# Two heads of relative offsets stored together in four 32-row transfers, and loaded back in one

## The edit

Two neighbouring steps (always an even one and the next) become one unit of storing and loading. SyncE waits until both are in `offs`, then stores them in four transfers: 32 rows x 2 heads x up to 544 columns each (the columns that the shift reads for these rows), where it was two transfers for each head, 64 rows x up to 576 columns. GpSimd loads both heads with one transfer of 128 x 2 x 512, one slot later in its program. The semaphores count pairs: four pairs of them instead of eight. The numbers of places (6 in `offs`, 16 in DRAM, 10 in `bias`) are as before.

```diff
-READ_AFTER = 5
+READ_AFTER = 6
...
-IN_FLIGHT = 8
-PARTS_STORED = 2
+PAIRED = 2
+IN_FLIGHT = 4
+PARTS_STORED = 4
 WRITTEN = 16 * PARTS_STORED
...
+        def landed(step):
+
+            pair = step // PAIRED
+            return pair % IN_FLIGHT, pair // IN_FLIGHT + 1
+
+        TURNS = STEPS // PAIRED // IN_FLIGHT
...
@@ SyncE @@
-                    if there(r, first, last):
-                        i = r % IN_FLIGHT
+                    if r % PAIRED == PAIRED - 1 and there(r, first, last):
+                        written, _ = landed(r)
 
                         sp.wait_ge(r_copied, STEPS * b + r + 1)
-                        turns = (r - RD_SLOTS) // IN_FLIGHT + 1
-                        need(sp, bias_loaded[i], 16 * (STEPS // IN_FLIGHT * b + turns), STEPS // IN_FLIGHT * least + turns)
+                        place, turns = landed(r - RD_SLOTS)
+                        need(sp, bias_loaded[place], 16 * (TURNS * b + turns), TURNS * least + turns)
+                        to = offset_dram[(r - 1) % RD_SLOTS:r % RD_SLOTS + 1].rearrange("a (p n) -> p a n", p=P)
+                        at = (STEPS * b + r - 1) % R_SLOTS
                         for part in range(PARTS_STORED):
                             size = P // PARTS_STORED
                             rows = slice(part * size, (part + 1) * size)
                             columns = slice(P - rows.stop, P - rows.stop + moved(r // H) + size)
-                            sp.dma_start(offset_dram[r % RD_SLOTS].rearrange("(p n) -> p n", p=P)[rows, columns],
-                                         offs[rows, (STEPS * b + r) % R_SLOTS, columns]).then_inc(r_written[i], 16)
+                            sp.dma_start(to[rows, :, columns], offs[rows, at:at + PAIRED, columns]).then_inc(r_written[written], 16)
...
@@ GpSimd @@
-                    if there(load, first, last):
-                        i = load % IN_FLIGHT
-                        need(pool, bias_loaded[i], 16 * (STEPS // IN_FLIGHT * b + load // IN_FLIGHT), STEPS // IN_FLIGHT * least + load // IN_FLIGHT)
-                        pool.wait_ge(r_written[i], WRITTEN * (STEPS // IN_FLIGHT * b + load // IN_FLIGHT + 1))
-
-                        need(pool, t_psum, STEPS * b + load - BIAS_SLOTS + 1, STEPS * least + load - BIAS_SLOTS + 1)
-                        pool.dma_start(bias[:, (STEPS * b + load) % BIAS_SLOTS, 0:moved(load // H)],
+                    if load % PAIRED == 0 and there(load, first, last):
+                        place, turns = landed(load)
+                        need(pool, bias_loaded[place], 16 * (TURNS * b + turns - 1), TURNS * least + turns - 1)
+                        pool.wait_ge(r_written[place], WRITTEN * (TURNS * b + turns))
+
+                        freed = load + PAIRED - BIAS_SLOTS
+                        need(pool, t_psum, STEPS * b + freed, STEPS * least + freed)
+                        at = (STEPS * b + load) % BIAS_SLOTS
+                        pool.dma_start(bias[:, at:at + PAIRED, 0:moved(load // H)],
                                        bass.AP(offset_dram.tensor, offset_dram.offset + load % RD_SLOTS * P * RW + P - 1,
-                                               [[RW - 1, P], [1, moved(load // H)]])).then_inc(bias_loaded[i], 16)
+                                               [[RW - 1, P], [P * RW, PAIRED], [1, moved(load // H)]])).then_inc(bias_loaded[place], 16)
...
@@ ScalarE, ahead of its copy into offs @@
                         before = r - R_SLOTS
-                        turns = before // IN_FLIGHT + 1
-                        need(act, r_written[before % IN_FLIGHT], WRITTEN * (STEPS // IN_FLIGHT * b + turns), STEPS // IN_FLIGHT * least + turns)
+                        written, turns = landed(before)
+                        need(act, r_written[written], WRITTEN * (TURNS * b + turns), TURNS * least + turns)
...
```

More of the change, by code:

```diff
@@ L560, in start_last_loads @@
             for done in r_written:
-                sp.wait_ge(done, WRITTEN * B * STEPS // IN_FLIGHT)
+                sp.wait_ge(done, WRITTEN * B * TURNS)
             sp.dma_start(last.wo_t, io["wo_attn"]).then_inc(last.wo_loaded, 16)
@@ L696, in body @@
                     if there(s, first, last):
-                        i = s % IN_FLIGHT
+                        loaded, turns = landed(s)
                         dve.wait_ge(s_psum, STEPS * b + s + 1)
-                        dve.wait_ge(bias_loaded[i], 16 * (STEPS // IN_FLIGHT * b + s // IN_FLIGHT + 1))
+                        dve.wait_ge(bias_loaded[loaded], 16 * (TURNS * b + turns))
                         nc.vector.memset(carrier[:, s % 2:s % 2 + 1], 0.0)
```

## What the kernel has to compute

```python
def _L0_attn_ref(x, Wq, bq, Wk, bk, Wv, bv, Wo, bo, relative_k, relative_v):
    # B = 16, L = 512, D = 256; 16 heads of dk = 16; MAX_LEN = 256
    ...
    rel_pos = jnp.arange(L)[None, :] - jnp.arange(L)[:, None] + (MAX_LEN - 1)
    rel_k = relative_k[rel_pos]
    rel_v = relative_v[rel_pos]
    scale = 1.0 / np.sqrt(dk).astype(np.float32)
    scores = jnp.einsum('bhld,bhrd->bhlr', Q, K) * scale
    scores = scores + jnp.einsum('bhld,lrd->bhlr', Q, rel_k)
    attn = jax.nn.softmax(scores, axis=-1)
    out = jnp.einsum('bhlr,bhrd->bhld', attn, V)
    out = out + jnp.einsum('bhlr,lrd->bhld', attn, rel_v)
    ...
```

## Baseline

| what | value |
|---|---|
| time, median of 3 executions | 444.75 us (441.01 to 448.22) |
| profiled execution: its own time, its span | 441.24 us, 439.5 us |
| TensorE matmuls busy, whole span | 390.3 us (89%) |
| VectorE, ScalarE, GpSimd busy | 305.1, 263.3, 137.2 us |
| DMA moved | 90.38 MB, mean 206 GB/s |
| 180 to 200 us: PE, DVE, ACT busy; DMA share; moved | 18.72, 14.20, 15.49 us; 0.95; 287 GB/s |
| 220 to 240 us: PE, DVE, ACT busy; DMA share; moved | 17.97, 12.97, 12.61 us; 0.96; 303 GB/s |
| granted TensorE clock in these two stretches | 1.00, 0.83 |

### One profiled run, no edit

The page is one execution under the profiler, slowest core; times in us unless marked ns, Lnnn a source line. Parts: engine busy times, 40 slices in busy tenths (PEclk is TensorE's granted clock), DMA queues, the critical chain, the costliest instruction groups (busy, mean ns, idle before and its releaser), DMA issues. The chain is left out here.

```text
span 439.5 us, 12540 instructions; the slowest of 8 cores (432.5 to 439.5 us)
## 1 busy us (share of the span) xinstructions
PE 390.3 (89%) x4863; PEld 285.6 (65%) x4863; DVE 305.1 (69%) x784; ACT 263.3 (60%) x573; POOL 137.2 (31%) x193
## 2 busy tenths in 40 slices
PE   6887878899999999987989999999949979889897
PEld 6764554656667766755657767766648635467796
DVE  4752488557777887866758788876224999985882
ACT  4455689756777978876757778842025136564630
POOL 4433122213123313222233222220019507642440
PEclk9896795589999999999879999999988989999999
DMA  7967889999999999999999988965921000000002
GB/s 205 313 213 187 251 254 272 300 281 292 301 298 279 348 279 288 272 296 269 339 298 289 304 273 304 310 200 140 340 90 36 0 0 1 1 1 1 0 1 97
DMA packets 45612, 90.38 MB, mean 206 GB/s; under 512 B 9008, under 2 KB 21424, under 8 KB 45296
## 3 DMA queue, kind: packets, MB, share of 16 engines
q1 hardware_dynamic: 35536, 57.32, 38.9%
q0 software_dynamic: 10016, 32.25, 27.3%
HBM read 49.69 MB, written 39.58 MB: 203 GB/s over the span
## 5 line engine op out<-in xcount | busy, mean ns | idle before, releaser
L657 POOL DMA_DIRECT2D bias<-offset_scratch x128 | 68.8, 538 | 194.1 <-DMA offset_scratch<-offs 160.8
L703 DVE CUSTOM_DVE_ANT_0 bias<-ap_s,bias 128x512 f32<-128x512 f32 x128 | 87.9, 687 | 38.8 <-issue 32.9
L803 ACT ACTIVATE bias<-bias,a_low 128x512 f32<-128x512 f32 x128 | 92.4, 722 | 31.0 <-DVE a_low L703 30.2
L721 DVE COPY probs_turned<-ap_t 128x512 f32<-128x512 f32 x128 | 87.9, 687 | 1.8 <-PE ap_t L877 1.8
L940 PEld LDWEIGHTS ap_rel<-probs_turned,rel_w 128*64 128x64 f32 x1792 | 64.0, 141 | 32.8 <-issue 24.2
L857 PE MATMUL ap_r<-table,q_st 64*128 64x320 f32 (+2 forms) x192 | 72.8, 429 | 11.4 <-ACT offs L784 9.2
L940 PE MATMUL ap_rel<-probs_turned,rel_w 128*64 128x64 f32 x1792 | 80.5, 233 | 2.3 <-DVE a_picked L742 1.1
L868 PE MATMUL ap_s<-k_st,q_st 64*128 64x512 f32 x128 | 68.7, 537 | 4.7 <-DVE a_low L703 4.7
L877 PEld LDWEIGHTS ap_t<-identity,bias 64*128 64x128 f32 x1024 | 58.4, 147 | 22.1 <-issue 20.3
L877 PE MATMUL ap_t<-identity,bias 64*128 64x64 f32 x1024 | 63.6, 238 | 5.8 <-DVE probs_turned L721 4.1
L786 ACT ACTIVATE offs<-ap_r 128x640 f32<-128x640 f32 x64 | 44.7, 698 | 20.1 <-PE ap_r L857 19.6
(11 more groups left out here) (179 smaller groups left out, 613.0 us busy)
## 6 DMA issues: line engine op xcount, KB each, us to landing
offset_scratch<-offs SPq DMA_DIRECT2D x192, 144.0 KB, 5.5
bias<-offset_scratch POOLq DMA_DIRECT2D x96, 256.0 KB, 6.3
offset_scratch<-offs SPq DMA_DIRECT2D x64, 112.0 KB, 4.4
bias<-offset_scratch POOLq DMA_DIRECT2D x32, 192.0 KB, 4.8
rel_w<-in_table_v SPq DMA_DIRECT2D x8, 640.0 KB, 14.4
q_st<-q_scratch SPq DMA_DIRECT2D x16, 128.0 KB, 7.6
k_st<-k_scratch SPq DMA_DIRECT2D x16, 128.0 KB, 5.8
probs_t<-in_w SPq DMA_DIRECT2D x2, 1024.0 KB, 11.1
```

The costliest lines, as they stand in the source:

```text
L657: pool.dma_start(bias[:, (STEPS * b + load) % BIAS_SLOTS, 0:moved(load // H)], bass.AP(offset_dram.tensor, offset_dram.offset + load % RD_ ...
L703: nc.vector.tensor_tensor_reduce(out=bias[:, place], in0=ps_s[:], in1=bias[:, place], scale=1.0, scalar=NEG, op0=ALU.add, op1=ALU.min, acc ...
L721: nc.vector.tensor_copy(probs_t[:, lb % 2, :, h].rearrange("p c (a l) -> p c a l", a=2), turned_halves.rearrange("p a c l -> p c a l")).th ...
L803: nc.scalar.activation(bias[:, place], bias[:, place], ACT.Exp, bias=low[:, place:place + 1], scale=-1.0, accum_out=sums[:, lb, h:h + 1]). ...
```

## Timing with the edit

Slower: a run takes 2.7% more time than it did.

| what | before | after |
|---|---|---|
| time, median | 445.08 us (441.01 to 448.22, 4 runs) | 455.74 us (452.79 to 459.04, 4 runs) |
| ratio, 95% interval | | 1.027 (1.016 to 1.038) |
| span of the profiled execution | 439.5 us | 451.0 us |
| DMA moved | 90.38 MB | 88.26 MB |

The interval lies clear of 1 and on both sides of 2%.

What follows compares the result with a forecast made beforehand. TensorE and the DMA engines were both taken as close to their limit in the attention. Added latency of 0.1 us a step, 10 us, less 3 or 4 us for fewer bytes, gave 451 us, range 435 to 468.

Steps and rivals of the forecast that it cites:

- The latency: From ScalarE's copy to landed load: 13 us in nine steps before, about 15 us in eight after; 4 us slack gone.
- one step of waiting for the second head: Head l's store by SyncE starts only after head l + 1 is copied, one step later, about 1.9 us.
- four issues instead of two: SyncE's last of four store issues goes out 1.9 us behind the first instead of 0.6.
- the larger load: GpSimd's load of two heads takes 7 us from issue to landing, where one head's took 6.3.
- The size of the loss: Each step takes 0.1 us more at the mean: 10 us in all, less 3 or 4 us for fewer bytes.
- The bytes: Stores carry 16 KB less a step, 2.1 MB over 128 steps, 7 us at 290 GB/s; half, 3 or 4 us, gained.
- ScalarE's `offs` places: ScalarE's reuse of an `offs` place keeps about 1.5 us of slack of its former 4.
- Where the time is lost: The added time, 0.1 us a step at the mean, falls most where queries and keys share the queue.
- The other side: DMA engines are the real limit; 3% fewer bytes and half the loads shrink both waits: 434 us; chance of faster 0.2.

## Afterwards

### Why the prediction was right on the time, and where its steps missed

The prediction was 451 us, range 435 to 468, with equal chances for slower by over 2% and for no difference; the kernel takes 455.7 us, 2.7% slower.

**The main cause.** The block of a pair's first head reaches VectorE later, and above all because one transfer now loads both heads and tells of its landing only when both are there. With the stores in pairs as changed, but each head loaded by a transfer of its own, the kernel took 445.8 us, 1.004 of before (0.999 to 1.008). With that load combined it takes 455.7 us, 1.027. Between these two, the time from the issue of the load to the landing of the first head's block goes from 5.8 to 7.0 us, and the whole way from ScalarE's copy from 15.8 to 17.1 us; before the change it was 15.1. Nine slots at 1.97 us are 17.7 us, out of which VectorE also needs its turn, so at 17.1 us the pipeline stalls: VectorE's wait for the load is 29.1 us instead of 15.1 (mean of the cores), and the mean step grows from 1.965 to 2.048 us, 10.6 us over 128 steps. That GpSimd's load stands one slot later in its program is not the cause: from the landing of the stores to its issue it took 0.57 us before and 0.55 after.

That it is the lateness and not the combined transfer as such was shown with two more slots between offsets and add. The same transfers then cost 0.5% against the kernel before with the same eleven slots (an estimate from the two intervals: between -0.3 and 1.2%), the wait for the load was 1.2 us, and the mean step 1.980 us against 1.959.

The Trainium skill, "DMA: Bandwidth & Descriptors", section "Why a DMA increments its semaphore by 16 and not by 1", says that only the full count means that all data has landed, and that a value on the way there doesn't tell which bytes have. The trace is in line with it: in one pair on core 6, whose first add could start at 252.28 us, that add waited 1.99 us for the load and the second for none. When the first head's own bytes landed, no view shows.

**The latency: right for the second head, wrong for the first, by errors that cancel.** The prediction gave 13 us from copy to landed load before, in nine steps, which left 4 us of slack. Measured are 15.1 us, and a block lay ready 2.0 us ahead of its add. What was missing is SyncE's own delay until it issues the first store, 1.1 us, taken as 0, and the later store's landing, 6.45 us from the start of its issue as a mean, where 5.5 us is the median of one store. After the change the prediction counted from the second head's copy and had 15 us in eight steps; measured are 15.1. So the slack was to go from 4 us to 0, and for the first head it went from 2.1 to 1.0.

For the first head (before: the even steps), counted from its own copy, the prediction's terms add 3.9 us: one step of waiting for the second head (1.9), four issues instead of two (1.3), and the larger load (0.7). Measured are 1.9 us in all. The wait added only 0.9 us: SyncE had issued the first store 1.1 us behind the copy already, and now issues it 0.1 us behind the second head's copy, 2.0 us behind the first's; the issues added 0.95 us, the landing of the last store became 0.5 us shorter, and the load 0.6 us longer. The step that was mis-sized most is the wait for the second head. The combined load was sized rightly against a load before the change (6.4 to 7.0 us); but with the stores in pairs a load by itself lands in 5.8 us, so that combining it there costs 1.2 us.

**The size of the loss: near, and in part by luck.** 0.1 us on a step was predicted, 10 us in all, less 3 or 4 us for the bytes; 0.083 us, 10.7 us in all, were measured, so most of the 4.7 us between 451 and 455.7 is that subtraction. But the 0.1 us was an estimate that no term of the prediction gives, and it stood beside a slack that was twice too large before and an added latency that was twice too large as well.

**The bytes: no gain seen.** 2.1 MB less were to bring 3 or 4 us. From 100 to 300 us the DMA share went from 0.93 to 0.90 and the rate from 283 to 272 GB/s on the same core while the time rose, so the engines had room, and room is worth nothing where the wait is for an arrival. With only the stores in pairs the kernel saves the same bytes and took 445.8 us, no less than before. How much of its own latency the smaller stores paid for there was not separated.

**ScalarE's `offs` places: wrong.** Its slack was to shrink to 1.5 us and waits to follow. Its wait for the store was 1.2 us after and 2.2 before, as the mean of the cores. With two more slots ahead of the add it rose to 12.4 us with the change, so with nine slots VectorE's wait comes ahead of ScalarE's limit.

**Where the time is lost: wrong.** It was to be mostly where queries and keys share the queue. The mean lag of the adds behind those of before is 1.3 us at step 24, 6.6 at step 64, 6.1 at step 80, 6.7 at step 88 and 10.9 at step 127. The last 39 steps have at most four loads of queries or keys, all before step 92, and lose 4.2 us; steps 64 to 88, whose stores go out among some 20 of these loads, lose 0.1 us.

**The other side.** Faster, at 434 us, if the DMA engines were the limit and landing times only their queue. Fewer bytes and half as many loads left the DMA engines idler (0.90) and the time longer. With two more slots ahead of the add, the kernel with the change and the one without took 450.1 and 449.7 us: the waits for the load went and those for the store grew (from 2.2 to 7.3 us without the change), so lead alone made neither faster than 445 us.

### What to carry to other kernels

A transfer that carries the work of two steps is as late as its second half, at both ends: it starts when the last input is there and reports when the last byte is. Before merging transfers of a pipeline, add up the legs from producer to consumer for the first item, with the issuing engine's own delay, and hold that against the slots times the step; here 2.1 us were left to the add as a mean before, 1.5 us with only the stores in pairs (0.4% slower) and 1.0 us with the loads combined (1.6 to 2.7%). Where little is left, merge the side that costs less (here the stores) and keep separate completions on the other. The Trainium skill, "DMA: Bandwidth & Descriptors", section "Rules for kernel authors", advises 1 MiB or more per transfer for bandwidth, and coalescing many small ones. The trace agrees on the rate of one transfer (512 KB landed in 7.4 us where 256 KB took 6.3), and the time still went the other way, since this pipeline lacked lead and not bandwidth.

### What the runs showed of the hardware that I had not expected

Changing the distance between offsets and scores by one slot, down in the kernel before or up in the changed one, gave 488.1 and 492.2 us against 445.0, while with two slots more the kernel before took 0.8% longer and the changed one 1.4% less. With an odd distance, two neighbouring 64-row matmuls use different row halves and start within 0.04 us of each other; with an even one they use the same half and start 0.26 and 0.23 us apart. What that costs hangs on the clock: at 2.4 GHz a step takes 1.98 us with eight or with ten slots, beside 1.93 us before and 2.00 after the change; at 1.2 GHz it takes 3.0 and 3.1 us, beside 2.2 and 2.1. And these two kernels stay at 1.2 GHz for longer, 59 and 68 us of steps 16 to 127 as the mean of the cores against 21 and 25; why they do is open. The Trainium skill, "TensorEngine Tiling (Array Packing)", section "Tiling Modes", says that different tiles can load weights and multiply in parallel, and the starts above agree; what they add is that the schedule's parity decides whether that happens.

A 32-row store of 136 KB landed in 4.9 us and a 64-row one of 144 KB in 5.5. The Trainium skill, "SBUF — State Buffer", section "Door 1: The DMA port swizzle (why `[64,N]` ≈ `[32,N]`)", says that partitions 0 to 63 reach no more ports than 0 to 31; the trace agrees in so far as a store of half the rows did not land later, though the four stores of a pair also go out as one burst, which was not separated.
